# Row scaling in two attention sums: half of the visits on GpSimd, half on VectorE

**Trace summary.** The page is one execution under the profiler, slowest core; times in us unless marked ns, Lnnn a source line. Parts: engine busy times, 40 slices in busy tenths (PEclk is TensorE's granted clock), DMA queues, the critical chain, the costliest instruction groups (busy, mean ns, idle before and its releaser), DMA issues. The chain is left out here.

```text
span 10750.4 us, 137753 instructions
## 1 busy us (share of the span) xinstructions
PE 6331.9 (59%) x24674; PEld 4941.0 (46%) x24675; DVE 5005.6 (47%) x12212; ACT 1331.9 (12%) x3940; POOL 5855.2 (54%) x5805
## 2 busy tenths in 40 slices
PE   4888875757466666555554555555555642222575
PEld 2888864546344444433333444444444442222454
DVE  6555558885444444355553222242222321114888
ACT  2222211213222222100001000010000300000000
POOL 3777740000288888777775777747777167763000
PEclk9898878988777777676766777677777655555798
DMA  4666674541377777644433222222222166663454
GB/s 147 189 190 187 186 231 152 169 136 35 69 104 105 104 104 105 111 134 137 133 117 91 82 82 82 82 75 81 83 83 83 41 193 204 201 193 99 129 170 155
DMA packets 835068, 1358.92 MB, mean 126 GB/s; under 512 B 112279, under 2 KB 488661, under 8 KB 834981
## 3 DMA queue, kind: packets, MB, share of 16 engines
q0 software_dynamic: 315328, 634.04, 26.7%
q1 hardware_dynamic: 385684, 562.46, 16.0%
q10 hardware_dynamic: 133968, 161.50, 4.8%
HBM read 943.05 MB, written 414.50 MB: 126 GB/s over the span
## 5 line engine op out<-in xcount | busy, mean ns | idle before, releaser
L1012 POOL DMA_INDIRECT rows_in<-table,gather_rows x2352 | 2500.5, 1063 | 1034.2 <-issue 511.1
L1103 PE MATMUL ps_p<-rows_in,hot 128*128 x5280 | 2000.5, 542 | 1584.6 <-SPq L976 1328.8
L1103 PEld LDWEIGHTS ps_p<-rows_in,hot 128*128 128x128 f32 x5280 | 1360.3, 271 | 2180.1 <-issue 1928.7
L1722 POOL DMA_INDIRECT scatter_sums<-regionC,idx x880 | 1387.3, 1576 | 307.1 <-issue 246.0
L956 DVE TENSOR_TENSOR regionC<-regionC,ps_p 128x257 f32 (+2 forms) x1320 | 558.6, 423 | 1767.9 <-DVEq L953 1569.1
L1464 PE MATMUL ps_p<-regionA 128*128 128x265 f32 (+1 forms) x3520 | 969.4, 435 | 426.0 <-DVE regionC L956 194.4
L1464 PEld LDWEIGHTS ps_p<-regionA 128*128 128x128 f32 x3520 | 735.3, 214 | 659.8 <-DVE regionC L956 239.3
L1012 POOL DMA_INDIRECT regionB<-table,gather_rows x784 | 848.4, 1082 | 344.5 <-issue 272.2
L1012 POOL DMA_INDIRECT regionC<-table,gather_rows x784 | 817.1, 1042 | 296.7 <-issue 265.1
L1927 PE MATMUL psS<-dst_scores,regionA 128*128 x1760 | 393.4, 362 | 793.7 <-issue 385.4
L1927 PEld LDWEIGHTS psS<-dst_scores,regionA 128*128 128x128 f32 x1760 | 383.7, 330 | 803.4 <-issue 803.4
(11 more groups left out here) (303 smaller groups left out, 8011.7 us busy)
## 6 DMA issues: line engine op xcount, KB each, us to landing
regionA<-edge_rows SPq DMA_DIRECT2D x880, 256.0 KB, 3.2
edge_rows<-regionB SPq DMA_DIRECT2D x196, 512.0 KB
edge_rows<-regionC SPq DMA_DIRECT2D x392, 256.0 KB
regionC<-srcrow_d SPq DMA_DIRECT2D x220, 256.0 KB
scatter_sums<-zero_rows ACTq DMA_DIRECT2D x8, 6400.0 KB, 42.3
regionA<-scatter_sums ACTq DMA_DIRECT2D x49, 1024.0 KB
rows_in<-table,gather_rows POOLq DMA_INDIRECT x2352
regionB<-rrow_d ACTq DMA_DIRECT2D x110, 256.0 KB
```

Of the source, the lines that this page charges most:

```text
L1012: g.indirect_dma_start(out=rows_of(b * per + j), out_offset=None, in_=table, in_offset=bass.IndirectOffsetOnAxis(ap=rows[j], axis=0), boun ...
L1103: x = te.matmul(ps[(u.c * VG + j) % NB][:, 0:width], hot[:, b, 2 * j + k, :], at_tile(G, slot[j] * 2 + k), start=k == 0, stop=k == 1)
L1722: g.indirect_dma_start(out=scat, out_offset=bass.IndirectOffsetOnAxis(ap=idx[:, b, j:j + 1], axis=0), in_=sums[:, b, j, :], in_offset=None ...
```

**Old kernel.**

| what | before |
|---|---|
| median of 3 runs (lowest to highest) | 10801.46 us (10778.44 to 10802.27) |
| profiled execution: its time / its span | 10752.12 us / 10750.4 us |
| busy over the whole span: PE, DVE, ACT, POOL | 6331.9, 5005.6, 1331.9, 5855.2 us |
| span's stretch 10000 to 10700 us (in the sum of layer 3): DVE, PE, ACT, POOL busy | 590.93, 486.25, 61.92, 0.00 us |
| the same stretch: granted TensorE clock, share of DMA engines busy | 0.89, 0.51 |

**Computes.**

```python
# layer 3; layer 0 has msg = alpha[:, :, None] * xl[src] with 4 heads
e_exp = jnp.exp(e - m[dst])
denom = segment_sum(e_exp, dst, n_nodes)
probs = e_exp / denom[dst]
xh = x.reshape(n_nodes, head_dim, num_heads)
msg = xh[src] * probs[:, None, :]
out = segment_sum(msg, dst, n_nodes)
```

**Change tried.** In both sums GpSimd scales visits 1 and 3 of every group and VectorE visits 0 and 2. The loads of odd visits signal semaphores of their own, TensorE waits for the even visits on `aux_full` and for the odd ones on `mid_full`, and `hot_free`, which VectorE raises after the additions of a group, lets GpSimd write into the half of `Gs` that the group used.

```diff
+        s_back_in = [[sem(f's_back_{k}{b}') for b in range(3)] for k in ('even', 'odd')]
+        back_free = [sem(f's_back_free{b}') for b in range(3)]
...
+                def scaled(b, lb, j, pair):
+                    w = LG[:, bass.ds(pair * 2, 2), :]
+                    out_ = Gs[:, b * GS + 2 * j:b * GS + 2 * j + 2, 0:D]
+                    if head_major:
+                        o = out_.rearrange('p s (h c) -> p s h c', h=heads)
+                        i = GL[:, lb, j].rearrange('p (s h c) -> p s h c', s=2, h=heads)
+                        return o, i, w.unsqueeze(3).to_broadcast([P, 2, heads, D // heads])
+                    o = out_.rearrange('p s (c h) -> p s c h', h=heads)
+                    i = GL[:, lb, j].rearrange('p (s c h) -> p s c h', s=2, h=heads)
+                    return o, i, w.unsqueeze(2).to_broadcast([P, 2, D // heads, heads])
...
-                                sp.dma_start(GL[:, b, j, :], ...).then_inc(s_back_in[b], 16)
+                                sp.dma_start(GL[:, b, j, :], ...).then_inc(s_back_in[j % 2][b], 16)
...
+                    @block.gpsimd
+                    def _(g):
+                        pairs = registers(g, f'pair_scale_{name}', VG)
+
+                        def scale(u):
+                            b, lb = (u.c % 2, u.c % LB)
+                            pair = of_visits(g, pair_of, u.val * VG, pairs, PAIRS - 1)
+                            g.wait_ge(hot_free[b], 1)
+                            g.sem_inc(hot_free[b], -1)
+                            g.wait_ge(s_back_in[1][lb], 16 * VG // 2)
+                            g.sem_inc(s_back_in[1][lb], -16 * VG // 2)
+                            for j in range(1, VG, 2):
+                                o, i, w = scaled(b, lb, j, pair[j])
+                                g.tensor_tensor(o, i, w, ALU.mult).then_inc(mid_full[b], 1)
+                        for t_ in turns(g, NU, 2 * LB, 0):
+                            scale(t_.at(0))
...
                             for j in range(VG):
-                                te.wait_ge(aux_full[b], 1)
-                                te.sem_inc(aux_full[b], -1)
+                                rows_scaled = (aux_full, mid_full)[j % 2][b]
+                                te.wait_ge(rows_scaled, 1)
+                                te.sem_inc(rows_scaled, -1)
...
                             one_hots(v, hot[:, b], u).then_inc(hot_full[b], 1)
-                            v.wait_ge(s_back_in[lb], 16 * VG)
-                            v.sem_inc(s_back_in[lb], -16 * VG)
-                            for j in range(VG):
...
+                            v.wait_ge(s_back_in[0][lb], 16 * VG // 2)
+                            v.sem_inc(s_back_in[0][lb], -16 * VG // 2)
+                            for j in range(0, VG, 2):
+                                o, i, w = scaled(b, lb, j, pair[j])
                                 v.tensor_tensor(o, i, w, ALU.mult).then_inc(aux_full[b], 1)
...
                             add_visits(v, u, regs, acc, ps, width, NB)
                             v.sem_inc(slot_kept[u.c % 2], 1)
+                            v.sem_inc(hot_free[u.c % 2], 1)
```

More of the change, by code:

```diff
@@ L1409, in attention_sum @@
             hot = part(room, LB * GS * D + 2 * GS * width, [2, GS, P])
-            s_back_in = [sem(f's_back_in_{name}{b}') for b in range(LB)]
-            back_free = [sem(f's_back_free_{name}{b}') for b in range(LB)]
             with ExitStack() as ctx:
                 ps = [bank(f'ps_p{i}', ctx) for i in range(NB)]
+                def scaled(b, lb, j, pair):
[8 more added lines that the diff above has]
+                    return o, i, w.unsqueeze(2).to_broadcast([P, 2, D // heads, heads])
                 with phase() as block:
@@ L1425, in back @@
                             for j in range(VG):
-                                sp.dma_start(GL[:, b, j, :], Eb[bass.ds(pair[j], 1), :, :].rearrange('a p c -> p (a c)')).then_inc(s_back_in[b], 16)
+                                sp.dma_start(GL[:, b, j, :], Eb[bass.ds(pair[j], 1), :, :].rearrange('a p c -> p (a c)')).then_inc(s_back_in[j % 2][b], 16)
                         for t_ in turns(sp, NU, LB, 0):
                             back(t_.at(0))
+                    @block.gpsimd
[13 more added lines that the diff above has]
+                            scale(t_.at(0))
                     @block.scalar
@@ L1476, in _ @@
                             v.sem_inc(slot_kept[b], 1)
+                            v.sem_inc(hot_free[b], 1)
                         zero_acc(v, acc_flat, NB)
@@ L1511, in _ @@
                             v.sem_inc(slot_kept[b], -1)
+                            v.wait_ge(hot_free[b], 1)
+                            v.sem_inc(hot_free[b], -1)
             s_add.base += NV + NB
```

**Outcome.** The kernel now needs 0.86% more time.

| | before | after |
|---|---|---|
| median (lowest to highest) | 10797.9 us (10778.44 to 10802.27), 4 runs | 10889.1 us (10870.35 to 10898.56), 4 runs |
| profiled execution: time / span | 10752.12 / 10750.4 us | 10884.03 / 10882.3 us |
| POOL busy over the span | 5855.2 us | 6548.9 us |
| sum of layer 0: first to last one-hots / one group, median | 673.3 us / 6.14 us | 686.5 us / 6.31 us |
| sum of layer 3: the same | 672.4 us / 6.13 us | 737.0 us / 6.75 us |

The change makes the kernel slower: ratio 1.0086, 95% interval 1.0067 to 1.0105, so 91 us. The two sums together are 13.2 + 64.6 = 78 us longer. The profiled executions lie 132 us apart, but 42 us of that is the stretch between the two sums, which the change doesn't touch: 7677 us in the profiled execution of before, 7719 in that of after, and 7688 to 7742 in the five experiments.

A forecast was written before the change was run, and what follows sets the result against it. VectorE was taken to bound both sums; taking turns, a group is 0.15 + 1.4 + 1.14 + 1.4 + 1.24 + 2.1 = 7.4 us, 1.3 more. Times 220 groups: +286 us, about 11,080 us, range 10,770 to 11,230 (eight in ten).

The forecast's parts named there:

- VectorE bounds both sums: In both sums, VectorE fills the 6.13 us of one group of four visits; TensorE, at 3.8 us, doesn't bind.
- the 4.9 that the prediction set for that case: Group time in both sums with two scalings off VectorE and no blocking; whole 10,530 us, one chance in ten.
- The saving: In each group of both sums, two scalings taken off VectorE save 1.24 us.
- The engines take turns: In every group GpSimd's scalings alternate with VectorE's one-hots and scalings: 7.4 us a group, 1.3 us more than before.
- The strongest way to the other side: VectorE's scalings directly follow the one-hots, GpSimd's second falls under the additions: group 6.0 us, whole about 10,775 us.
- What GpSimd's scalings cost VectorE: In each group, two GpSimd scalings of about 1.4 us, estimated from 0.73 at half size, alternate with VectorE's work.
- The layout of the weights: In GpSimd's scalings, a broadcast pattern dear on GpSimd would raise the whole time over 11,200 us.

**Why the prediction was right in direction and wrong in size.**

The forecast was 11,080 us, 280 more than before, in a range of 10,770 to 11,230; 10,889 was measured, 91 more. The time lies in the range because the range was wide (460 us); the forecast loss was three times the measured one.

**The main cause.** GpSimd's multiplication reads SBUF, and VectorE's instructions with two SBUF inputs, the one-hots and the scalings, don't run beside it. The change starts GpSimd 0.46 us ahead of the one-hots in the median group of four visits. In layer 3 the one-hots (VectorE's comparison that builds a group's one-hot matrices) took 1.89 us instead of 1.22 and the first of VectorE's two scalings 1.75 instead of 0.68; that is 1.72 us of waiting per group against 1.2 saved. With the same kernel and only GpSimd's start moved behind VectorE's last scaling of the group, so that it runs beside the additions, the time was 10,570 us against 10,776 for the kernel before measured beside it, ratio 0.9815. With GpSimd filling its rows twice with a constant in place of the product, so that it reads nothing, it was 10,578 us against 10,798 in one run. The hand-over between the engines costs 0.09 us a group, and in the whole sum of layer 3 the additions waited 0.6 us for TensorE, so rows that come late aren't the cause. It is where GpSimd's reads lie that makes the change slow.

**VectorE bounds both sums: right.** It filled all 6.13 us of a group before. Without GpSimd's reads in its way a group took 5.03 us, against the 4.9 that the prediction set for that case. The difference is mostly the semaphore instruction added to VectorE's program, which the prediction put at nothing: the idle time before the one-hots rose from 0.44 to 0.53 us, as it did (to 0.54) when that instruction and a short multiplication on GpSimd were added to the kernel before. The saving was put at 1.24 us for two scalings, from their recorded lengths; these overlap a little, and four take 2.41 us from the first to the additions, so two are 1.20.

**The engines take turns: right, with exceptions.** The order was as forecast: GpSimd, one-hots, GpSimd, VectorE's two scalings, additions, with one-hots and first scaling held back in 108 of 110 groups of layer 3 and no addition lengthened. In layer 0, 16 of 110 groups went otherwise: GpSimd did both its scalings, since VectorE reached its one-hots only after 1.09 us of idle time, and the one-hots alone waited, 2.11 us long. The strongest way to the other side, in which VectorE keeps its scalings in a row behind the one-hots and GpSimd's second scaling falls under the additions, was not the order in either layer: GpSimd, which had been waiting, went in between. The Trainium skill, page "SBUF — State Buffer", section "Who interferes with whom", says that a VectorE instruction with two SBUF inputs contends with a GpSimd instruction that reads SBUF and not with one that only writes it. The traces agree: beside GpSimd's fills the one-hots took 1.23 us, beside its multiplications 1.89.

**What GpSimd's scalings cost VectorE: the step that failed.** The prediction put a GpSimd scaling at about 1.4 us, by doubling the 0.73 us of a multiplication of half the size, hid 0.29 us of the first in VectorE's idle time, and counted the rest of the first and the whole of the second as waiting: 1.11 + 1.4 = 2.5 us a group. Measured were 1.3 us in layer 0 and 1.7 in layer 3. Two things were mis-sized.

- The length. Twice the size isn't twice the time: alone, the scaling takes 1.04 us in layer 0 and 1.27 in layer 3. Counted as the prediction counts, these would give waits of 1.79 and 2.25 us.
- The part of it that VectorE waits for, 0.5 us less in either layer. GpSimd starts 0.46 us ahead of the one-hots, in time in which VectorE was idle anyway, and not 0.29. And it holds VectorE back for less than it is recorded with: the one-hots waited 0.44 and 0.66 us, 0.15 less than what was left of the first scaling, and VectorE's first scaling waited 0.85 and 1.06 us, 0.2 less than GpSimd's second takes. A row of the trace before had shown it: a VectorE instruction that takes 0.41 us alone ended 0.28 us after the GpSimd multiplication that it had waited for, so it had gone on about 0.13 us before that one's recorded end.

The sum with the measured terms, medians, comes out in both layers:

| us per group | forecast | layer 0 | layer 3 |
|---|---|---|---|
| before | 6.13 | 6.14 | 6.13 |
| two scalings less | -1.24 | -1.21 | -1.20 |
| more idle time before the one-hots | 0 | +0.09 | +0.09 |
| one-hots wait | +1.11 | +0.44 | +0.66 |
| first scaling waits | +1.4 | +0.85 | +1.06 |
| sum | 7.4 | 6.31 | 6.74 |
| measured | | 6.31 | 6.75 |

The waits were forecast at 2.5 us and measured at 1.3 and 1.7. What VectorE saves, 1.2 us, is nearly as large, so waits forecast at one and a half times to twice their size made the difference three times too large.

**The layout of the weights: named as a risk, but not costed.** The prediction said that a broadcast pattern dear on GpSimd would bring over 11,200 us, and costed both layers alike. Layer 3, where a row of eight weights is repeated, lost 64.6 us, and layer 0, where each weight is repeated over neighbouring elements, only 13.2. When layer 3's sum multiplied in layer 0's layout, on both engines, it fell from 737.0 to 688.7 us in one run and a group from 6.75 to 6.31. So the pattern was dear, by 48 us, but both layouts lay below the 1.4 us of the forecast. The Trainium skill, page "GPSIMD Engine Reference", section "Elementwise — side-by-side cycle accounting", gives about 2.6 cycles per element for such an instruction with two inputs; as an estimate, 512 elements at the 1.2 GHz of that section make 1.1 us. The trace has 1.04 and 1.27 on either side of it.

**What to carry to other kernels.**

Before work is moved from VectorE to GpSimd, list which of VectorE's instructions beside it read two operands from SBUF, and place GpSimd's reading beside the others; here it lengthened none of the additions, which take one operand from PSUM; other instructions with one SBUF input were not tried. Where it starts matters more than how much is moved: the same split of the scalings was 0.9% slower than before at one starting point, 1.8% slower at a second and 1.9% faster at a third. And where a change trades a saving against a wait of its own size, cost the wait from an instruction of the same shape and access pattern and subtract the idle time it can hide in, as the result is a small difference of two large terms.

**What the runs showed of the hardware that was not expected.**

- A semaphore instruction in VectorE's program runs ahead of the vector instructions before it. Placed behind the second scaling, it ran 2.38 us before that scaling began and let GpSimd start 1.9 us before it; the change's own `hot_free`, placed behind the additions, ran 0.31 us before the last one ended. Raised by the scaling itself, it let GpSimd start 0.54 us after the scaling's end (2.42 to 2.96 us after the start of the one-hots).
- An engine that is already waiting comes in between two instructions of the other even when those are queued back to back: with GpSimd started during the one-hots, each of VectorE's two scalings waited and took 1.75 us in layer 3, alone 0.68. One that comes later waits for the other's next instruction: where VectorE's one-hots came 1.02 us after the start of GpSimd's first scaling of 1.04 us, GpSimd's second had just begun, and they took 2.11 us.
- GpSimd's multiplication of 128x512 takes 1.04 us when each weight is repeated over neighbouring elements and 1.27 us when a row of eight weights is repeated; VectorE takes 0.68 us for both. GpSimd's multiplication of 128x256 took 0.73 us, that of 128x384 with one and the same input twice 0.83 us.
- A recorded GpSimd scaling holds VectorE for about 0.2 us less than its length: 0.85 of 1.04 us, 1.06 of 1.27.
